# Moving two magnitude sums from VectorE to ScalarE and reordering the opening of a gated mLSTM and ternary feed-forward block

## What was changed

- The magnitudes of up's piece 1 and of down's piece 2 are summed on ScalarE and no longer on VectorE. ScalarE now has all of up's pieces; the semaphore counts follow.
- VectorE makes the token statistics, centres and scales of the first sequence and quantises its first tile ahead of the mean of up's weight; before, that quantisation stood behind it. The running maximum of sequence 1 stands behind the token statistics, the logarithm of the forget gate behind the scaling of the heads.
- ScalarE takes the reciprocal deviation of the tokens ahead of up's last sum, and quantises and copies the first tokens behind one sign of gate's pieces; the signs of the first piece of up and of gate's pieces 1 and 2 stand later.
- GpSimd waits for the token statistics before it scales gate's piece 1.
- TensorE's filler products: 12 and 20 become 6, 5 and 8, the last 8 standing behind the transposes of the first tokens.

```diff
--- before.py
+++ after.py
@@ -486,6 +486,7 @@
             for p in range(NP):
                 masks(0, p)
             scale_weight(0, 0)
+            gp.wait_ge(ln2_step, 4)
             scale_weight(0, 1)
             gp.wait_ge(winv_step, WINV[1] + 2)
             scale_weight(0, 2)
@@ -670,15 +671,15 @@
             head_rms(0)
             forget_gate(1)
             magnitudes(1, 0, 2)
-            magnitudes(1, 2, 3)
-            magnitudes(1, 3, 4)
+            magnitudes(1, 1, 3)
+            magnitudes(1, 2, 4)
             tokens_rstd(0)
+            magnitudes(1, 3, 5)
             sign_weight(0, 0)
-            sign_weight(0, 1)
-            sign_weight(1, 0)
             quantise_second(0)
             tokens(0, 0)
-            sign_weight(0, 2)
+            sign_weight(1, 0)
+            sign_weight(0, 1)
             exponentials(1, 0, 1)
 
             def step(b, n, m, par):
@@ -689,6 +690,7 @@
                     exponentials(n, 1, npar)
                 relu_square(b, 0, 0)
                 if third:
+                    sign_weight(0, 2)
                     exponentials(n, 1, npar)
                     relu_square(b, 0, 1)
                 if n is not None:
@@ -709,14 +711,16 @@
                 elif prev:
                     quantise_high(b - 1, 1)
                 else:
-                    magnitudes(2, 0, 5)
+                    magnitudes(2, 0, 6)
                 relu_square(b, 0, 2)
                 if n is not None:
                     heads(n, 1)
                     exp_minus_max(n, npar)
                 if third:
-                    magnitudes(2, 1, 6)
+                    magnitudes(2, 1, 7)
                 relu_square(b, 0, 3)
+                if third:
+                    magnitudes(2, 2, 8)
                 if n is not None:
                     heads(n, 2)
                 if prev and n is not None:
@@ -1044,25 +1048,23 @@
             mean_squares(0)
             weight_scale(0)
             gates_in(1)
-            magnitudes(1, 1)
-            log_forget(1)
             dve.wait_ge(tanh_done, 1)
             scale_heads(0)
-            cumulative(1, 1)
+            log_forget(1)
             residual(0, 0)
             second_residual(0, 0)
+            cumulative(1, 1)
+            token_stats(0, 0)
             dve.wait_ge(rows_spread, NP)
             running_max(1, 1)
-            token_stats(0, 0)
             token_centres(0, 0)
+            quantise_tokens(0)
             weight_scale(1)
             dve.wait_ge(winv_step, WINV[1])
             nc.vector.tensor_tensor(wprod[:, 0:1], wmean[:, 0:1], wmean[:, 0:1], ALU.mult).then_inc(winv_step, 1)
             dve.wait_ge(winv_step, WINV[1] + 1)
             nc.vector.tensor_tensor(wprod[:, 1:2], wprod[:, 0:1], wmean[:, 1:2], ALU.mult).then_inc(winv_step, 1)
             scale_weight(1, 0)
-            dve.wait_ge(winv_step, WINV[1] + 2)
-            quantise_tokens(0)
             dve.wait_ge(enm_ready, 1)
             negated_max(1)
             scale_weight(1, 1)
@@ -1091,8 +1093,6 @@
                 if n is not None:
                     weigh(n, 4)
                     weigh(n, 5)
-                if not prev:
-                    magnitudes(2, 2)
                 hidden(b, 0, 2)
                 if n is None:
                     hidden_cols(b - 1, 1)
@@ -1179,8 +1179,8 @@
         def _(pe):
             def weight_total(m):
 
-                pe.wait_ge(asum_done[0], (2, 3, 5)[m])
-                pe.wait_ge(asum_done[1], (2, 5, 7)[m])
+                pe.wait_ge(asum_done[0], (2, 2, 3)[m])
+                pe.wait_ge(asum_done[1], (2, 6, 9)[m])
                 if m > 0:
                     pe.wait_ge(winv_step, WSUM[m - 1])
                 nc.tensor.matmul(yb[:, 0:4], ones[:, :], asum[:, m, :], start=True, stop=True).then_inc(total_done, 1)
@@ -1372,10 +1372,11 @@
             a_rows(1, 1)
             keep_warm(8, ub[1])
             max_columns(1)
-            keep_warm(12, ub[1])
+            keep_warm(6, ub[1])
             weight_total(1)
-            keep_warm(20, ub[1])
+            keep_warm(5, ub[1])
             token_columns(0)
+            keep_warm(8, ub[1])
 
             def step(b, n, m, par):
                 npar = 1 - par
```

## The computation

```python
def weight_quant(w):
    scale = 1.0 / jnp.clip(jnp.mean(jnp.abs(w)), EPS, None)
    return jnp.clip(jnp.round(w * scale), -1.0, 1.0) / scale
def act_quant(x):
    scale = 127.0 / jnp.clip(jnp.max(jnp.abs(x), axis=-1, keepdims=True), EPS, None)
    return jnp.clip(jnp.round(x * scale), -128.0, 127.0) / scale
def bitlinear(x, w):
    return act_quant(x) @ weight_quant(w).T

x = x + jnp.tanh(g_xattn[0]) * mlstm(layernorm(x), ctx, ctx, ...)   # 8 heads of 64, each head RMS-normalised
y = layernorm(x)
h = jnp.square(jax.nn.relu(bitlinear(y, w_gate))) * bitlinear(y, w_up)
x = x + jnp.tanh(g_ffn[0]) * bitlinear(h, w_down)
```

## The kernel as it stood

| | |
|---|---|
| median of 3 runs | 606.54 us (606.44 to 607.38) |
| profiled execution, its own time | 606.26 us |
| its span in the profile | 604.5 us |
| TensorE busy | 579.7 us (96%) |
| VectorE busy | 529.8 us (88%) |
| ScalarE busy | 449.5 us (74%) |
| GpSimd busy | 125.8 us (21%) |
| mean granted TensorE clock | 0.992 |
| first gate product of the feed-forward | starts at 46.74 us |

### Its profile

One profiled execution on the slowest core, in us unless ns is written; L12 is line 12 of the kernel. 1 busy time (PEld: TensorE's weight loads), 2 busy tenths in 40 slices (PEclk: granted clock), 3 DMA queues, 4 the chain that ended last, 5 costly groups with the idle time before them and its releaser, 6 DMA issues.

```text
span 604.5 us, 18405 instructions
## 1 busy us (share of the span) xinstructions
PE 579.7 (96%) x6584; PEld 340.3 (56%) x6584; DVE 529.8 (88%) x1152; ACT 449.5 (74%) x922; POOL 125.8 (21%) x284
## 2 busy tenths in 40 slices
PE   8997779999999999999999999999999999999996
PEld 4744445656565565656565565656565565656452
DVE  3899998998989898998989898998989899897964
ACT  4789779687786868687786868687686868687662
POOL 3255052120121212020121212031121212021100
PEclk9999879999999999999999999999999999999999
DMA  8958132050504114060503205050502305030000
GB/s 304 383 199 300 46 122 72 21 193 2 195 17 142 67 38 171 3 206 0 192 17 120 90 23 186 0 209 0 188 21 91 118 18 192 3 106 1 20 36 35
DMA packets 44113, 62.68 MB, mean 104 GB/s; under 512 B 1848, under 2 KB 25648, under 8 KB 44080
## 3 DMA queue, kind: packets, MB, share of 16 engines
q1 hardware_dynamic: 44080, 62.24, 29.3%
HBM read 53.72 MB, written 8.51 MB: 103 GB/s over the span
## 4 chain that ended last, share of the span: by engine, by line
PE 77%; DVE 8%; ACT 6%; issue 5%; POOL 2%; DMA 1%; DVEq 0%; SPq 0%; ACTq 0%; POOLq 0%
PE yb L1230 16%; PE gb L1204 16%; PE ub L1204 16%; PE tp L1251 8%; PE ab L1238 7%; PE ab L1218 4%; PE tp L1278 3%; PE ab L1261 2%; PE ab L1239 2%; POOL stage L446 2%; DVE stage L806 1%; PE ab L1312 1%; ACT wgT L535 1%; ACT wdT L535 1%; DMA xs<-in_x 1%
## 5 line engine op out<-in xcount | busy, mean ns | idle before, releaser
L1204 PE MATMUL gb<-wgT,xqT 128*128 128x512 bf16 x512 | 133.5, 384 | 0.1
L1204 PE MATMUL ub<-wuT,xqT 128*128 128x512 bf16 x512 | 132.8, 382 | 0.6 <-DVE stage L806 0.5
L1230 PE MATMUL yb<-wdT,stage 128*128 128x512 bf16 x512 | 120.6, 380 | 1.8 <-ACT stage L557 1.8
L543 ACT ACTIVATE relu<-gb 128x512 f32<-128x512 f32 x128 | 75.1, 587 | 45.9 <-PE gb L1204 45.6
L806 DVE TENSOR_TENSOR stage<-relu,ub 128x512 f32<-128x512 f32 x128 | 86.8, 678 | 15.4 <-ACT relu L545 14.5
L1204 PEld LDWEIGHTS ub<-wuT,xqT 128*128 128x128 bf16 x512 | 49.7, 99 | 64.0 <-DVE stage L806 5.4
L545 ACT ACTIVATE relu<-relu 128x512 f32<-128x512 f32 x128 | 80.8, 631 | 4.1
L933 DVE SCALAR_TENSOR_TENSOR dmat<-ab,dmat 128x384 f32<-128x384 f32 x128 | 65.0, 548 | 19.0 <-POOL dmat L454 13.5
L1230 PEld LDWEIGHTS yb<-wdT,stage 128*128 128x128 bf16 x512 | 47.1, 98 | 49.9 <-ACT stage L557 1.1
L1204 PEld LDWEIGHTS gb<-wgT,xqT 128*128 128x128 bf16 x512 | 46.1, 101 | 45.1 <-issue 1.3
L454 POOL TENSOR_SCALAR_AFFINE_SELECT dmat<-dmat 128x256 f32<-128x256 f32 x128 | 55.4, 461 | 62.9 <-ACT dmat L603 50.4
(11 more groups left out here) (131 smaller groups left out, 896.4 us busy)
## 6 DMA issues: line engine op xcount, KB each, us to landing
dmat<-max_rows SPq DMA_DIRECT2D x15, 1024.0 KB, 5.0
values<-in_ctx_v SPq DMA_DIRECT2D x16, 520.0 KB, 7.6
xs<-in_x SPq DMA_DIRECT2D x16, 512.0 KB, 5.8
cT<-in_ctx_t SPq DMA_DIRECT2D x16, 512.0 KB, 6.9
out<-stage SPq DMA_DIRECT2D x32, 256.0 KB, 2.0
stage<-in_w_gate SPq DMA_DIRECT2D x4, 1024.0 KB, 12.8
stage<-in_w_up SPq DMA_DIRECT2D x4, 1024.0 KB, 13.8
stage<-in_w_down SPq DMA_DIRECT2D x4, 1024.0 KB, 7.1
```

Source lines behind the costliest of these rows:

```text
L543: nc.scalar.activation(relu[:, c % 2, :], gb[c % 2][:, :], ACT.Relu).then_inc(g_free, 1)
L1204: last = nc.tensor.matmul(bank[c % 2][:, :], xqT[par][:, t, d, :], w[:, d, c * CH:(c + 1) * CH], start=(d == 0), stop=(d == KD - 1))
L1230: done = nc.tensor.matmul(yb[:, :], hqT[:, c, :], wdT[:, c, :], start=(c == 0), stop=(c == KF - 1))
```

## A guess before measuring

No single engine was taken to bound the first 100 us; TensorE is full from about 92 us. The opening's 0.4 us and the second stretch's gain, in one chain, sum to 1.8 us: 604.7 us, range 602.9 to 606.6 us.

## Measured

The edit hardly moved the run time (-0.44%).

The changed kernel takes 603.75 us (602.31 to 605.11, 10 runs) against 606.49 us (604.96 to 607.38, 10 runs) before it: a ratio of 0.9956, 95% interval 0.9943 to 0.9970, or 2.7 us less.

A forecast was written before the change was run, and what follows sets the result against it.

The forecast's parts named there:

- down's sum: Second stretch, VectorE full: the sum leaving it at 62.28 us brings what follows forward about 1.8 us, the opening's 0.4 included.
- the opening: First stretch: the added 2.1 us fill ScalarE's 2.5 us of waits, so its queue is only about 0.4 us ahead.
- Chunk 2 then goes by ScalarE's relu: Second stretch: the gain stops at about 1.8 us, as chunk 2's relu stays on ScalarE and comes only 0.4 us sooner.
- down's weight scale: VectorE's weight scale, at 75.34 us in the kernel before, was to come at 73.5 us.
- A start of the steady state d earlier ends the kernel d earlier: From about 92 us TensorE is full and unchanged, so any gain d at that start reaches the kernel's end whole.
- TensorE's first gate product comes about 4 us earlier: Opening: first tokens and TensorE's first gate product about 4 us earlier, later chunks still waiting for ScalarE's signs and exponentials.
- ScalarE's second sum delays the head copies by about 1 us: The sum falls into ScalarE's idle 0.88 and 1.06 us before the head copies; VectorE, busy with maxima, does not see the delay.
- The feared slower case, 608.6 us: ScalarE's second sum holds back head copies and columns gating TensorE, costing the whole 2.1 us; slower by over 0.2%: chance 0.10.

## Looking back

### Why the prediction was right, and where some of its steps were not

The prediction was 604.7 us with a range of 602.9 to 606.6 us, faster with a chance of 0.63. The kernel went from 606.49 to 603.75 us, ratio 0.9956 (0.9943 to 0.9970). Direction and range were right, and so was the wait that limits the gain. The split of the gain between the parts of the change was wrong, and its size came out low: 1.8 us were forecast and 2.7 us measured.

- **The cause of the gain.** The gain came from VectorE reaching one product sooner, up to the point at which ScalarE sets that product's start. In the kernel before, VectorE came late to its product for chunk 2: ScalarE's square for it ended at 62.80 us, and the product began at 64.47 us. The change takes sums of 2.27 us each off VectorE ahead of that product, which now begins at 62.01 us, behind a wait of 1.78 us for ScalarE's square; counted from a common instruction it comes 2.2 us sooner, and the scale of down's weight with it. Either part of the change is enough for a gain that the times can't tell from the whole one. With down's sum put back on VectorE and the rest of the change left in, the kernel took 602.20 us against 605.43 us for the kernel before, ratio 0.9939 (0.9921 to 0.9956). With down's sum moved and nothing else, it took 603.46 us against 605.43 us, ratio 0.9962 (0.9948 to 0.9977).

- **What the opening needs.** It needs both of its halves: the new order with no sum moved took 605.06 us, and up's sum moved in the old order 604.42 us, both against 605.49 us. Only with both do the second sequence's first exponentials on ScalarE come 2.3 us sooner. VectorE then waits only 0.36 us ahead of its products with them, where it waited 0.91 us in the kernel before and 1.63 us with the sum alone, and is 2.1 us ahead at chunk 1 (1.9 us counted from a common instruction).

- **The opening was put at 0.4 us: mis-sized.** The prediction said that ScalarE's idle 2.5 us take up the added 2.1 us of sum, so that its queue, and with it the opening, is 0.4 us ahead. ScalarE's queue is indeed little ahead where that was read: the relu of chunk 2 starts at 60.73 us and not at 61.56 us, 0.8 us, of which 0.3 us was there before the changed part began. But in the kernel before, chunk 2 did not wait for ScalarE; it waited for VectorE. The work that leaves VectorE in the opening, 2.27 us, counts just as much for that product as the sum right in front of it. The prediction gave the gain to the piece of VectorE's list that stood last, and priced the earlier one by ScalarE's queue alone.

- **Down's sum was put at the rest, about 1.4 us: near by itself, nothing measurable on top.** Moved alone in the kernel before, it gave 2.0 us. Behind the new opening VectorE would otherwise stand idle: it waits 1.78 us for ScalarE's square in front of chunk 2, and putting the 2.27 us sum back there makes chunk 2 only 0.3 us later. The parts are worth 3.2 and 2.0 us apart and 2.7 us together.

- **Chunk 2 then goes by ScalarE's relu: right.** That was the prediction's reason to stop at 1.8 us. VectorE's wait for the square shows it, and so does a doubled sum on ScalarE ahead of that relu: chunk 2 and down's weight scale each came 2.1 us later, and the kernel took 605.22 us against 605.43 us, ratio 0.9994 (0.9982 to 1.0006). The limit itself was set a little low. From the end of the square at 62.80 us, 0.4 us sooner, to the product at 64.47 us are 2.1 us; measured were 2.2 us. Down's weight scale was forecast for 73.5 us and came at 72.89 us. As this limit holds whichever sum is taken away, the total fell into its range although the split was wrong. That is luck.

- **"A start of the steady state d earlier ends the kernel d earlier": not exact.** The second half of down's first product starts 1.4 us sooner, counted from a common instruction. The same product thirteen steps later is 2.7 us sooner, as much as the medians differ. The kernel before took 445.47 us between the two and the changed one 444.13 us. 0.37 and 0.59 us of this difference fell in the first two steps: in the first TensorE waited 0.17 us for VectorE's product, in the second it stood idle for 0.40 us without a releaser in the profile. In six of the seven kernels compared with the one before, the gain at the late product is within 0.2 us of that of the medians. In the one with the doubled sum it is 1.0 us more, and its profiled execution is the fastest of its twelve. With one execution of each kernel it stays open whether the steps differ by kernel or by execution.

- **TensorE's first gate product comes about 4 us earlier: 3.1 us.** It starts at 43.67 us and not at 46.74 us.

- **ScalarE's second sum delays the head copies by about 1 us, and nobody sees it: the delay was there, but TensorE was missed.** Against the same kernel with that sum left on VectorE the first copy comes 1.6 us later, and with the sum moved alone it comes 1.2 us later than in the kernel before. The new opening hides this: the copies begin at 67.19 and 68.62 us, and in the kernel before at 67.72 and 69.17 us. What the step missed is TensorE. In the profiled executions its waits changed places, from 3.16 us ahead of the cumulative sum to 3.43 us ahead of down's first product. The lower clock moved with them, from a stretch in which GpSimd was still scaling down's weights to the product itself: its eight matmuls took 3.60 us instead of 1.90 us. Filler products in that wait kept the clock and brought the steady state 0.84 us sooner; their 602.47 us against 605.43 us, ratio 0.9944 (0.9926 to 0.9961), is not distinguishable from the changed kernel's. With down's sum on VectorE the wait is 0.63 us, the product takes 1.90 us, and the steady state starts 0.49 us sooner. That would be a small price of this sum where its gain is gone, but it is seen in one execution of each, and the times don't separate the two.

- **The feared slower case, 608.6 us, did not come**, because the opening's added sum filled idle time of ScalarE and down's sum stands behind ScalarE's relus of chunks 2 and 3. The doubled sum shows how near it was: the same 2.1 us ahead of chunk 2's relu cost nearly the whole gain.

### What to carry to other kernels

When several pieces of work leave a full engine ahead of one product, price them together: sum what leaves, and stop at the next engine's arrival time at that product. Which piece gets the credit is then no property of the piece, and the second one moved may be worth nothing that can be measured. Before work is moved onto an engine, look whether the list of that engine puts what others wait for behind it: here the moved sum gave 0.1% in the old order, the new order 0.2% without the move, and both together 0.6%.

### What the runs showed of the hardware

GpSimd and VectorE were slower beside each other. GpSimd's scaling of gate's piece 2, four instructions of 128x512, took 3.83 us in the kernel before and 6.03 us in the changed one. First before, then after:

```profile
42.24 3.83 POOL L446 TENSOR_SCALAR stage<-stage,winv 128x512 f32<-128x512 f32 x4 [6.13 <-DVE wprod L1062]
```

```profile
41.61 6.03 POOL L446 TENSOR_SCALAR stage<-stage,winv 128x512 f32<-128x512 f32 x4 [1.88 <-DVE wprod L1066]
```

In the kernel before, VectorE scaled only one piece of up beside the first of the four and began the next near their end, at 45.51 us. In the changed kernel it worked on up's weights with hardly a pause all through the four:

```profile
41.43 1.28 DVE L795 TENSOR_SCALAR stage<-stage,winv 128x2048 f32<-128x2048 f32 x1
...
42.71 1.64 DVE L795 TENSOR_SCALAR stage<-stage,winv 128x2048 f32<-128x2048 f32 x1
```

VectorE's scaling that began ahead of GpSimd's first instruction took 1.28 us, and the next one, with GpSimd already at work, 1.64 us. The Trainium skill, page "SBUF — State Buffer", section "SBUF: two separate sides", says that the two engines share a pair of ports as an exclusive lock: a GpSimd instruction takes it, and so does one of VectorE in a performance mode that uses both of its ports, or with two inputs in SBUF while GpSimd reads it, and the second to start is held for the whole instruction. The slowing of both agrees with it; no run here moved the one away from the other to show it by itself.

TensorE's granted clock stood at 0.50 between 84 and 88 us, the 1.2 GHz level, behind a wait of 3.43 us, and at 1.00 in the same place with that wait filled. The Trainium skill, page "TensorE: Matmul & The Clock Gate", section "Part 1: The HAM clock gate (the "warmup" mystery)", describes a gate with the two levels 1.2 and 2.4 GHz that goes by how busy TensorE has lately been, and this agrees. The length of a single wait did not decide it. With a wait of 3.16 us ahead of the cumulative sum, near 77 us, the clock was 0.55 from 76 to 80 us in the kernel before. With one of 3.19 us at the same place it stayed at 1.00 from 76 to 84 us in the kernel with the new order alone. What was not expected is that an earlier arrival can go with a lower clock where it counts: in the four kernels whose clock held there and whose next wait was not filled, TensorE came early to down's product, waited 2.75 to 3.43 us for it, and ran it in 2.65 to 3.60 us. In the three whose clock fell there, the later wait was 0.61 to 1.00 us and the product took 1.90 us.
